# Output projection and routing of batch 0 inside the attention, choice of experts for batch 1 inside the third expert stage

## What was changed

Four things move. The output projection of batch 0 (8 tiles) is done between heads 16 and 17, in banks that the attention uses otherwise; for it TensorE first waits until scores, maxima and query rows in flight have been read. Layer norm, its transposes, the router's products, the choice of experts, the count and the slots of stage 2 are placed in heads 24 to 31, which are now written out one by one instead of in a loop. Scatter 2 stands behind the last head on GpSimd, where the norms of two groups stood; these norms go to VectorE. Behind the attention only batch 1 is projected, and expert stage 2 follows; the router of stage 3 stands behind its second block on VectorE, count and slots behind its fifth. The weights of stage 3 come after its blocks. The router's scratch gets places of its own, and `early_xh`, `early_xl` hold the halves of batch 0's norm, since `xh` and `xl` serve as a ring in the attention.

```diff
+        ROOTS_IN, NORMS_IN, TURNS_IN, LOGITS_IN, ROUTER_IN, GAP_IN, COUNT_IN = 24, 25, (26, 27), 28, (28, 29), 30, 31
+        ALONE = 24
...
-        def run_heads(eng, head):
+        def run_heads(eng, head, between):
...
+            head(H, 0, (0, 1, 1, 1))
+            between()
+            head(H + 1, 1, (1, 1, 1, 1))
+            with eng.Fori(H // 2 + 1, ALONE // 2) as p:
+                head(2 * p, 0, (1, 1, 1, 1))
+                head(2 * p + 1, 1, (1, 1, 1, 1))
+            for h in range(ALONE, NH):
+                head(h, h % 2, (1, 1, 1, 1), last=h == NH - 1)
... sync
-                    sp.wait_ge(o_turned, 2 * NT)
+                    sp.wait_ge(o_turned, NT)
...
-                        if part == 0 and g == 3:
+                        if part == 0 and g == (3, 9)[k]:
                             load_blocks(PARTS * k + 1)
... gpsimd
-            run_heads(pool, head)
-
-            for g in range(2):
-                ln_norm(2, g)
+            run_heads(pool, head, lambda: None)
+
             scatter(2)
             scatter(3)
             gather(2)
... scalar
+                    if s == 1 and isinstance(h, int):
+                        if h == ROOTS_IN:
+                            for g in range(2):
+                                ln_root(2, g)
+                        if h in TURNS_IN:
+                            ln_high(2, TURNS_IN.index(h))
+                        if h == GAP_IN:
+                            gap_exp(2)
...
+            run_heads(act, head, lambda: project_batch(0))
+            act.wait_ge(wcol_ready, 6)
+            project_batch(1)
             ln_root(2, TG - 1)
...
             blocks(2)
             blocks(3)
+            gap_exp(3)
... tensor
+                    if c == 0 and isinstance(h, int):
+                        if h in TURNS_IN:
+                            pe.wait_ge(xl_ready, 2 * TG + TURNS_IN.index(h) + 1)
+                        if h == LOGITS_IN:
+                            pe.wait_ge(logit_read, 3)
+                        if h == COUNT_IN:
+                            pe.wait_ge(slot_ready, 3)
...
+                    if s == 1 and isinstance(h, int):
+                        if h in TURNS_IN + (LOGITS_IN, COUNT_IN):
+                            pe.wait_ge(head_ready, HALVES * h - 1)
+                        if h in TURNS_IN:
+                            turn_ln(2, TURNS_IN.index(h))
+                        if h == LOGITS_IN:
+                            logits(2)
+                        if h == COUNT_IN:
+                            count(2)
...
+            def project_batch(b):
+
+                first = b * JB
+                turn_heads(first, 0)
+                for n in range(first, first + JB, 2):
+                    turn_heads(n + 1, 1)
+                    project(n, 0)
+                    if n + 2 < first + JB:
+                        turn_heads(n + 2, 0)
+                    project(n + 1, 1)
+
+            def early_project():
+
+                u_ = HALVES * (H + 1) - 1
+                pe.wait_ge(head_ready, HALVES * H)
+                pe.wait_ge(exp_done, STEPS * (H + 1))
+                pe.wait_ge(smax_red, TPG * (u_ + 3))
+                pe.wait_ge(q_lo, u_ + 4)
+                pe.wait_ge(maxrows_ready, u_ + 2)
+                project_batch(0)
+                pe.wait_ge(o_added, JB)
+
+            run_heads(pe, head, early_project)
+            for t in range(STEPS - LAG, STEPS):
+                values(NH - 1, BATCH - 1, t)
+            pe.wait_ge(head_ready, UNITS)
+            project_batch(1)
+            pe.wait_ge(o_added, NT)
+            turn_ln(2, 2)
             turn_ln(2, TG - 1)
-            logits(3)
-            count(3)
-            blocks(2)
+            blocks(2, aside=((0, lambda: logits(3)), (4, lambda: count(3))))
             blocks(3)
... vector
+                    if isinstance(h, int) and h == NORMS_IN and s in (0, STEPS // HALVES):
+                        ln_norm(2, s * HALVES // STEPS)
+                    if s == 1 and isinstance(h, int):
+                        if h in TURNS_IN:
+                            ln_low(2, TURNS_IN.index(h))
+                        if h in ROUTER_IN:
+                            router(2, (ROUTER_IN.index(h),))
+                        if h == COUNT_IN:
+                            slots(2)
+                            weights(2)
...
+            run_heads(dve, head, lambda: project_batch(0))
+            normalise(UNITS - 1, NH - 1, 1)
+            project_batch(1)
             ln_norm(2, TG - 1)
-            router(2)
-            slots(2)
-            ln_low(2, TG - 2)
+            ln_low(2, 2)
             ln_low(2, TG - 1)
-            weights(2)
-            router(3)
-            slots(3)
+            blocks(2, aside=((1, lambda: router(3)), (4, lambda: slots(3))))
+            blocks(3)
             weights(3)
-            blocks(2)
-            blocks(3)
```

More of the change, by code:

```diff
@@ L73, in macaron_block @@
         w1h, w1l, w2h, w2l = ([sb(f"{n}{f}", [P, E * P], F16) for f in range(FB)] for n in ("w1h", "w1l", "w2h", "w2l"))
+        early_xh = sb("early_xh", [P, SEQ], F16)
+        early_xl = sb("early_xl", [P, SEQ], F16)
         brow = sb("brow", [P, F + D], F16)
@@ L147, in macaron_block, with router_views @@
         zeros = view(7232, 512)
[L148 to L153, removed]
+        def router_views(at):
+            three = [view(at + i * NT * E, NT * E).rearrange("p (n e) -> p n e", e=E) for i in range(3)]
+            sel = view(at + 384, PICKS * NT * E).rearrange("p (r n e) -> p r n e", r=PICKS, e=E)
+            placed = view(at + 640, PICKS * PT * E).rearrange("p (r n e) -> p r n e", r=PICKS, e=E)
+            grid = [view(at + 768 + i * E * E, E * E).rearrange("p (a e) -> p a e", e=E) for i in range(3)]
+            slot32 = view(at + 960, PICKS * PT).rearrange("p (r n) -> p r n", r=PICKS)
+            passed = view(at + 1024, NB * (E - 1)).rearrange("p (b e) -> p b e", e=E - 1)
+            return *three, sel, placed, *grid, slot32, passed
+        ROUTER_AT = [512, 512, 3104, 512]
         g32 = [view(2048 + 512 * i, 512) for i in range(2)]
@@ L187, in macaron_block @@
         maxrows = [sb(f"maxrows{i}", [TPG, P], F16) for i in range(2)]
-        oh = [view(1024 * i, 512, F16) for i in range(2)]
-        ol = [view(1024 * i + 512, 512, F16) for i in range(2)]
+        oh = [view(3104 + 1024 * i, 512, F16) for i in range(2)]
+        ol = [view(3104 + 1024 * i + 512, 512, F16) for i in range(2)]
         x_in = [sem(f"x_in{i}") for i in range(TG)]
@@ L202, in macaron_block @@
         bias_turned, bias_ready = sem("bias_turned"), sem("bias_ready")
-        stats_ready, var_ready, sd_ready, rstd_ready, xn_ready, xn_pool, xn_turned, xh_ready, xl_ready = (
-            sem(n) for n in ("stats_ready", "var_ready", "sd_ready", "rstd_ready", "xn_ready", "xn_pool", "xn_turned",
+        stats_ready, var_ready, sd_ready, rstd_ready, xn_ready, xn_turned, xh_ready, xl_ready = (
+            sem(n) for n in ("stats_ready", "var_ready", "sd_ready", "rstd_ready", "xn_ready", "xn_turned",
                              "xh_ready", "xl_ready"))
@@ L245, in macaron_block, with xh_of, xl_of @@
         DVE_SPLITS = (2, 10, 13)
-        STATS_AT, ROOT_AT, TURN_AT = (2, 4, 6), (3, 5, 7), (4, 6)
-        POOL_NORMS = ((2, 0), (2, 1))
-        DVE_NORMS = [(n, g) for n in range(3) for g in range(TG) if (n, g) not in POOL_NORMS]
+        ROOTS_IN, NORMS_IN, TURNS_IN, LOGITS_IN, ROUTER_IN, GAP_IN, COUNT_IN = 24, 25, (26, 27), 28, (28, 29), 30, 31
+        ALONE = 24
         def ln_bank(n, g):
+            if n == 2:
+                return bank[(0, 0, 7, 1)[g]]
             return bank[6 + g % 2]
+        def xh_of(n, g):
+            return early_xh[:, g * TGW:(g + 1) * TGW] if n == 2 and g < 2 else xh[:, g * TGW:(g + 1) * TGW]
+        def xl_of(n, g):
+            return early_xl[:, g * TGW:(g + 1) * TGW] if n == 2 and g < 2 else xl[:, g * TGW:(g + 1) * TGW]
         def eight_heads(m, n):
@@ L274, in logit_bank, with count_bank, turned_bank, out_bank @@
         def logit_bank(i):
-            return bank[5] if i < PARTS else bank[0]
+            return bank[(5, 5, 0, 7)[i]]
+        def count_bank(i):
+            return bank[(4, 4, 0, 7)[i]]
+        def turned_bank(i, c):
+            return bank[2 + 2 * i + c]
+        def out_bank(i):
+            return bank[6 + i][:, 0:D]
         def u_bank(i):
@@ L284, in extra @@
             return duo[(c + k) % 2]
-        def run_heads(eng, head):
+        def run_heads(eng, head, between):
             head(0, 0, (0, 0, 0, 0))
             head(1, 1, (0, 0, 0, 0))
[L290 to L298, removed]
+            with eng.Fori(1, H // 2 - 1) as p:
+                head(2 * p, 0, (0, 0, 0, 0))
+                head(2 * p + 1, 1, (0, 0, 0, 0))
+            head(H - 2, 0, (0, 0, 0, 1))
+            head(H - 1, 1, (0, 0, 1, 1))
+            head(H, 0, (0, 1, 1, 1))
[6 more added lines that the diff above has]
```

(147 more changed lines are left out.)

## What the kernel has to compute

```python
def ffn(x, gate_w, w1, b1, w2, b2):              # E = 8 experts, F = 512, top 2
    logits = x @ gate_w
    top_w, top_idx = top_k(logits, 2)
    top_w = softmax(top_w)
    combine = zeros((t, E)).at[arange(t)[:, None], top_idx].add(top_w)
    h = gelu(einsum('td,edf->tef', x, w1) + b1)  # exact gelu
    y = einsum('tef,efd->ted', h, w2) + b2
    return einsum('ted,te->td', y, combine)

def attn(z, ...):                                # 16 heads of 64, sequence 1024
    q, k, v = (z @ w @ fc_w + fc_b for each of q, k, v)
    attn = softmax(q @ k.T / 8)
    return (attn @ v) @ fco_w + fco_b            # 1024 columns back to 128

x = x + 0.5 * ffn(layernorm(x))
x = x + attn(layernorm(x))
x = x + 0.5 * ffn(layernorm(x))
```

## The kernel as it stood

| what | value |
|---|---|
| time, median of 3 runs | 950.16 us |
| the profiled execution's own time; its span | 951.85 us; 950.1 us |
| busy: TensorE, VectorE, ScalarE, GpSimd | 802.4, 682.6, 535.1, 609.1 us |
| TensorE busy, 810 to 820 and 820 to 830 us | 0.84 and 0.00 of 10 us each, granted clock 0.50 |
| TensorE busy, 830 to 840 us | 8.05 of 10 us, granted clock 0.59 |
| first gather of the last stage | 920.90 us |

### One profiled run, no edit

One profiled execution on the slowest core, in us unless ns is written; L12 is line 12 of the kernel. 1 busy time (PEld: TensorE's weight loads), 2 busy tenths in 40 slices (PEclk: granted clock), 3 DMA queues, 4 the chain that ended last, 5 costly groups with the idle time before them and its releaser, 6 DMA issues.

```text
span 950.1 us, 30730 instructions
## 1 busy us (share of the span) xinstructions
PE 802.4 (84%) x11729; PEld 551.3 (58%) x11729; DVE 682.6 (72%) x1184; ACT 535.1 (56%) x1007; POOL 609.1 (64%) x589
## 2 busy tenths in 40 slices
PE   1179997269999999999999999999999996099960
PEld 1179996125555555555555555555555786099960
DVE  6845467578788888888878888888887677345552
ACT  2366464146666666666666666666666543066730
POOL 3870244518888888888888888888888411750714
PEclk9999898579999999999999999999999997589985
DMA  9643121000000000000000000000000000142222
GB/s 255 181 148 99 40 67 51 20 0 3 3 2 0 0 0 0 0 0 1 2 3 3 3 1 0 0 0 0 0 0 2 2 2 2 63 141 79 75 68 57
DMA packets 50957, 32.59 MB, mean 34 GB/s; under 512 B 5448, under 2 KB 48624, under 8 KB 50880
## 3 DMA queue, kind: packets, MB, share of 16 engines
q1 hardware_dynamic: 46784, 23.10, 8.9%
q0 software_dynamic: 4096, 8.40, 2.9%
HBM read 17.00 MB, written 14.42 MB: 33 GB/s over the span
## 4 chain that ended last, share of the span: by engine, by line
PE 80%; POOL 7%; DVE 6%; issue 3%; DMA 2%; ACT 2%; POOLq 0%; ACTq 0%; SPq 0%; DVEq 0%
PE bank L1053 12%; PE bank L1052 12%; PE bank L1065 8%; PE duo L1040 7%; PE bank L1067 7%; PE bank L1069 7%; POOL sorted_in L472 4%; POOL heads L485 3%; PE bank L832 3%; PE bank L740 2%; PE bank L739 2%; PE bank L741 2%; PE duo L1018 2%; PE duo L1019 1%; PE bank L1115 1%
## 5 line engine op out<-in xcount | busy, mean ns | idle before, releaser
L1456 DVE TENSOR_REDUCE tilemax<-duo 128x1 f16<-128x1024 f32 x256 | 301.5, 1221 | 54.8 <-PE duo L1040 53.9
L526 POOL TENSOR_TENSOR work<-work 128x512 f16<-128x512 f32 x190 | 213.5, 1137 | 41.4 <-ACT work L704 41.4
L704 ACT ACTIVATE work<-bank 128x512 f32<-128x512 f32 x256 | 152.8, 597 | 94.4 <-PE bank L1053 94.4
L1053 PE MATMUL bank<-work,keys_h 128*128 128x512 f16 x512 | 194.2, 379 | 0.0
L1052 PE MATMUL bank<-work,uk 128*128 128x512 f16 x512 | 193.9, 379 | 0.0
L526 POOL TENSOR_TENSOR plow<-xl 128x512 f16<-128x512 f32 x126 | 142.4, 1152 | 45.0 <-ACT xl L704 45.0
L485 POOL DMA_INDIRECT heads<-sorted_out,slot x64 | 64.8, 1013 | 130.1 <-DMA sorted_out<-work 111.8
L1065 PEld LDWEIGHTS bank<-work 128*128 128x128 bf16 x1024 | 95.7, 97 | 44.5 <-issue 21.3
L1065 PE MATMUL bank<-work 128*128 128x65 f16 x1024 | 120.7, 193 | 0.0
L1067 PE MATMUL bank<-work 128*128 128x64 f16 x1024 | 120.7, 195 | 0.0
L1069 PE MATMUL bank<-work 128*128 128x65 f16 x1024 | 119.4, 191 | 0.0
(11 more groups left out here) (229 smaller groups left out, 2374.4 us busy)
## 6 DMA issues: line engine op xcount, KB each, us to landing
heads<-sorted_in SPq DMA_DIRECT2D x44, 128.0 KB, 2.5
sorted_out<-work SPq DMA_DIRECT2D x44, 128.0 KB, 1.9
heads<-ffn_w SPq DMA_DIRECT2D x8, 512.0 KB, 7.3
sorted_in<-work SPq DMA_DIRECT2D x24, 128.0 KB, 2.1
x<-attn_z SPq DMA_DIRECT2D x4, 256.0 KB, 4.4
sorted_in<-heads,slot POOLq DMA_INDIRECT x64, 2.2
heads<-sorted_out,slot POOLq DMA_INDIRECT x64, 2.5
work<-maxrows SPq DMA_DIRECT2D x64, 1.0 KB
```

The source lines that it names most:

```text
L526: pool.tensor_tensor(plow[s % RING], prob[s % RING], hi, ALU.subtract).then_inc(plow_pool, 1)
L704: act.activation(prob[s % RING], bank[2 + s % 2][:, :], ACT.Exp, scale=SCALE).then_inc(exp_done, 1)
L1053: pe.matmul(bank[2 + s % 2][:, :], keys_h[:, k], q2[i][:, t], start=False, stop=True).then_inc(st_done, 1)
L1456: dve.tensor_reduce(tilemax[c][:, n:n + 1], extra(c, n + n // 2), AX.X, ALU.max).then_inc(smax_red, 1)
```

## Timing with the edit

Faster: a run takes 1.0% less time than it did.

The changed kernel takes 941.57 us (median of 6 runs, 938.77 to 943.04); the kernel before took 951.84 us beside it (948.0 to 952.45). The ratio is 0.9899, interval 0.9881 to 0.9918: 1.0% faster. The forecast was 929 us, range 919 to 941. The profiled execution's span is 939.8 us, 10.3 us less than before.

The account below looks back on a forecast made before the run. TensorE sets the time in the attention; behind it lies a 79 us chain, 30 of them nearly without TensorE. Sum: 950 - 52 + 24.5 + 5 + 4 - 2 = 929.5 us; expected 929 us, between 919 and 941.

Parts of the forecast that it names:

- the part behind the attention: Between attention and expert blocks: 79 us shrink to about 27 us without the first half's routing and scatters, removing 52 us.
- the second half's routing: In the third expert stage: choice and slots, 6.3 us of VectorE, stop the blocks for about 4 us.
- the clock: Before the expert blocks: the clock no longer falls to half, which gives back some 2 us.
- The second half's scatter: Third expert stage: starts about 15 us into a 43 us stage, needs 24 with its load, just fits.
- the projection of batch 0 inside the attention: In the attention: the first half's output projection adds some 24.5 us, with draining and resuming.
- The filling: Start of the output projection: filling the pipeline takes 4.3 us.
- eight full steps: Output projection: eight tiles, following each other at 2.2 us, take 17.8 us.
- draining and resuming: Around the first half's projection in the attention: included in its some 24.5 us, beyond 4.3 + 17.8.
- 5 us of stalls: In the attention: fitting square root, norm, choice and slots into VectorE's idle time adds some 5 us.
- VectorE's idle sixth: In the attention from 500 to 700 us: VectorE is busy 165.86 of 200 us; the routing must fit the rest.
- The case named as the strongest way to slower: Last eight heads stall 3 us each, 24 in all; fourth expert stage waits 5 to 10; near 957 us; slower 0.04.

## Afterwards

### Why the prediction was wrong: stalls of 21.5 us in the last heads, where 5 were counted

Right was the part behind the attention. The forecast was that taking routing and scatters of the first half out of the serial chain leaves about 27 us between attention and expert blocks, with 52 us gained there, and that 2 are lost to the second half's routing less the clock. The trace has 26.0 us from the last normalisation (794.52) to the first block product (820.56), where there were 81.0 before, and 119.2 us from there to the end instead of 117.0: 55.0 gained and 2.2 lost, 52.7 us together. The second half's scatter, which was said just to fit under the third expert stage, does: TensorE is busy 9.06 of 10 us where the fourth stage begins. Not as said was the clock: the first blocks still ran at half of it, though for 3.4 us (from 820.6) instead of 5.1 (from 833.1).

Near was the projection of batch 0 inside the attention, put at 24.5 us: the head that holds it grew by 20.3. The filling came out as forecast, at 4.2 us (499.75 to 503.98), but the last product ends 15.2 us later (519.13) and not the 17.8 of eight full steps, and draining and resuming took about 1 us where 2.4 were counted.

Wrong was the step that 5 us of stalls are enough for the routing in the last heads, since square root, norm, choice and slots must fit into VectorE's idle sixth. Heads 24 to 31 grew by 21.5 us. This one term, 16.5 us too small, is the miss; the projection (4.2 us less than forecast) and the part behind the attention (about 2.7 us better) lie on the other side. The case named as the strongest way to slower had these stalls nearly right, at 24 us, but joined them to a wait of the fourth expert stage that did not come. The sum with what was measured: -52.7 behind the attention and +42.4 in it (20.3 and 21.5, and 0.6 elsewhere) give the 10.3 us by which the span shrank.

The main cause is that these pieces stand on VectorE as lumps in front of what TensorE needs next, the score maxima above all. In the trace TensorE stood idle for 14.5 us in these heads, 13.7 of them in waits for VectorE, where before it never waited: 8.9 us in six waits for the maxima (behind the norms, their low 16-bit halves and the router) and 2.6 in one wait for a low half of the probabilities, behind the slots. Two stretches at half the granted clock, 6.8 us together, cost about 3.4 more, and some 2.7 us are TensorE's own transposes, router products and count, which were moved into a stretch where it had no idle time; the sum had nothing for them. The last two figures are estimates from the trace.

With the whole routing put behind the attention and nothing else changed, heads 24 to 31 together went back to their length of before, the attention ended 22 us earlier, and the kernel took 935.9 us, faster than the change as made (941.6), though the routing then cost 13.5 us in series. With four more norm tiles put behind each of the two groups in head 25, no other engine touched, that head grew by 5.1 us and the kernel took 947.2: there a longer VectorE chain passes to TensorE about one to one, and the lower clock adds to it. With the same eight norm tiles set one by one into half heads where VectorE waits anyway, their cost fell from 5.4 to 2.0 us, at 938.0 us. For the norms this rules out the rivals: it is not that heads are written out in full, not added waits of TensorE, and not a plain want of VectorE's time. For router and slots the waits in the trace say the same, but no run took them apart.

So the idle sixth is real but comes in pieces. These are VectorE's two main waits in the kernel before, from 500 to 700 us (us in all, how often, the longest), ahead of a pair of maxima and ahead of a query row:

```profile
DVE tilemax L1456 <- PE duo L1040: 19.2, 35, 0.9
DVE work L1448 <- ACT work L695: 9.0, 18, 0.6
```

None of them is longer than 0.9 us. The kernel keeps the scores in two buffers, so that TensorE can't run far ahead to pay for late maxima (this is read from the program, not tried); the first lump of four norm tiles, 2.6 us, used up what gap there was and stopped TensorE for 2.1 us.

Two things made it worse, and both were missed. VectorE's operations last longer in the attention than behind it, where the length of choice and slots (6.3 us) had been read. Here are VectorE's groups in heads 24 to 31 of the changed kernel (busy us, mean ns of one):

```profile
L1243 DVE TENSOR_SCALAR heads<-x,mv,rstd 128x128 f32<-128x128 f32 x8 | 5.7, 770 | 0.1
L1362 DVE TENSOR_TENSOR work<-work 128x64 f32<-128x64 f32 x2 | 1.2, 642 | 0.0
L1331 DVE TENSOR_TENSOR work<-work,top 128x64 f32<-128x64 f32 x2 | 1.1, 564 | 0.1
L1334 DVE TENSOR_REDUCE first<-work 128x8 f32<-128x64 f32 x2 | 0.4, 220 | 0.1
```

The same lines between 805 and 842 us, behind the attention:

```profile
L1243 DVE TENSOR_SCALAR heads<-x,mv,rstd 128x128 f32<-128x128 f32 x8 | 2.2, 342 | 0.1
L1331 DVE TENSOR_TENSOR work<-work,top 128x64 f32<-128x64 f32 x2 | 0.5, 225 | 0.1
L1334 DVE TENSOR_REDUCE first<-work 128x8 f32<-128x64 f32 x2 | 0.4, 220 | 0.1
L1362 DVE TENSOR_TENSOR work<-work 128x64 f32<-128x64 f32 x2 | 0.4, 222 | 0.0
```

A norm tile takes 770 ns instead of 342, a product of two tiles 642 or 564 instead of 222 or 225, while a reduction keeps its 220. GpSimd subtracts halves in the attention for most of the time (169.75 of 200 us before) and is idle or only issues scatters behind it. The Trainium skill, GPSIMD Engine Reference, section Key points, says that GpSimd shares its SBUF interfaces with VectorE and that VectorE's operations with two SBUF inputs or in a two-port mode contend with it. The trace agrees: the products of two SBUF tiles stretch, in the mean to 2.5 and 2.9 times, and the one-input reductions do not. The norm tile, which reads one tile, stretches to 2.3 times; the trace does not show in which mode it runs. The means hide two cases. In head 28 such a product took 0.86 us beside a subtraction of GpSimd, and the next two of them took 0.22 each while GpSimd stood idle; the norm tiles of head 25 take 0.86 to 1.08 us or 0.33 to 0.35.

And some stops of TensorE are followed by a granted clock of half, the lower of its two levels (1.2 and 2.4 GHz), though not all. In the changed kernel it fell to 0.50 at 664 to 666 us, behind the stop of 2.1 us by the first norm group, and to 0.50 again at 784 to 786, behind the slots in head 31, and the matmuls that follow take twice as long for some microseconds; behind the stop of 3.0 us by the router, which ends at 744 us, it stayed at 1.00. With the norms set one by one the same stop of 3.0 us by the router went with half the clock (0.50 from 738 to 744 us), and that head took 22.7 us instead of 20.1. The forecast counted only the clock won back before the expert blocks.

What was not tried: the shares of the router (6.2 us) and of count, slots and weights (5.2 us) were seen in the trace, and as part of the whole when the routing stood behind the attention, but these pieces were not spread over gaps one by one.

### What to carry to other kernels

A busy share of 83% on a helper engine isn't 17% to give away: read from the timeline how long its single waits are and which engine waits for what follows, and put no piece there that is longer than one of them. Time such a piece by rows taken beside the same neighbours: here a norm tile took 770 ns in the mean beside GpSimd's work and 342 without it. Count also what the piece puts on the engine that sets the time. And compare the hidden place with the plain one: here 13.5 us in series were cheaper than 21.5 us under the attention.

### What the runs showed of the hardware

Switching ScalarE's function in the middle of the attention was cheap here. These are its rows in head 24 of the changed kernel:

```profile
640.77 0.60 ACT L731 ACTIVATE work<-bank 128x512 f32<-128x512 f32 x1 [0.20 <-PE bank L1087]
641.38 1.28 ACT L571 ACT_TABLE_LOAD   x1
642.68 0.30 ACT L571 ACTIVATE sd<-var_eps 128x4 f32<-128x4 f32 x2
643.00 1.28 ACT L731 ACT_TABLE_LOAD   x1
644.29 1.09 ACT L731 ACTIVATE work<-bank 128x512 f32<-128x512 f32 x2
```

To the square root and back takes 644.29 - 641.37 = 2.9 us with the roots themselves, and the head grew by 1.2 us only. The Trainium skill, ScalarE: Activation LUTs, section What ACT_TABLE_LOAD costs, gives about 1283 ns for the load and another 1380 ns of draining for every switch. The load agrees with the 1.28 us here; of the draining these rows show nothing, as the next function starts 0.02 us behind the load.
